# Slot attention in a decoder kernel: units written out, keys and values read in place, squares added by halves on VectorE

## The chip, the cores and the metric

One core of one Trainium2 chip runs the kernel. The metric is the device time of one execution in microseconds (us); lower is better. The kernel before took a median of 4944.0 us over three runs (4942.63 to 4946.26).

## The reference, cut to what matters

The program is a decoder of two layers over x of 4 x 1024 tokens x 256 channels in float32; six operators follow each other, each with a residual and a layer norm. The change lies in the fifth, slot attention: the 1024 tokens of each of the 4 batches are slots, the 77 context rows P are its inputs, and three rounds of the same update are made.

```python
k_proj = rmsnorm(P, input_norm_w) @ Wk.T
v_proj = rmsnorm(P, input_norm_w) @ Wv.T
for _ in range(3):
    sn = slots * rsqrt(mean(slots * slots, -1) + 1e-6) * slot_norm_w
    scores = einsum(sn @ Wq.T, k_proj) * D ** -0.5   # batch x slots x 77
    attn = softmax(scores, axis=-2)                  # over the slots
    attn = attn / (sum(attn, axis=-1) + 1e-6)
    updates = einsum(attn, v_proj)
    slots = gru_cell(updates, slots)                 # reset, update, new; sigmoid, sigmoid, tanh
x = layernorm(x + slots)
```

The GRU cell is r = sigmoid(xr + hr), z = sigmoid(xz + hz), n = tanh(xn + r hn), result (1 - z) n + z h, where the x parts come from the updates and the h parts from the slots.

## The kernel before, in words

Tokens lie on the free axis and channels on the 128 partitions, in two chunks (C = 2). Everything is float32. The stage before `slot_attention`'s units makes `keys` (the query weights are folded into them, so scores are one product of keys and slots) and `vals` (already multiplied with the input weights of the cell), for all four batches.

The work is cut into **units**: a unit is one batch in one round, so there are 12, numbered n = 4 r + b. Each unit has an attention (line 744 on TensorE, 810 on ScalarE, 864 on GpSimd, 911 on VectorE) and four cells (lines 768, 841, 872, 934), one for each half of the tokens (512 columns) and chunk of the channels. `schedule` (line 659) sets the order, the same on every engine: while unit n's cells run, the attention of the next unit a = n + 1 is made between them. Part 0 stands before cell 0, part 1 after cell 0, part 2 after cell 1, part 3 after cell 2. The attention of unit 0 is made ahead of all, without cells beside it. In each round three of the units are one hardware loop (`Fori`, line 673) on each engine, and the fourth is written out after it; inside the loop the batch is a register and slices are `bass.ds`.

A logical float32 product of 512 columns stands in the trace as two matmul records, so 92 records make one unit with its successor's attention: 6 + 3 products in each of four cells (72 records: lines 775, 786, 788), 4 for the mean of squares (8 records, line 751), 4 for the scores (8 records, line 758) and 2 for the mass, the sum over the context (4 records, line 765).

The lines that matter:

- **Part 0.** ScalarE squares the unit's slots, both chunks at once, into `ssq` (line 815). GpSimd copies the batch's keys into `key_b` (line 869).
- **Part 1.** TensorE sums the squares over the channels with `mean_w`, two chunks for each half (line 751), then makes the scores (line 758). ScalarE turns the mean into its inverse root by Ln and Exp (lines 822, 826), VectorE scales the scores and takes their maximum (lines 918 to 922).
- **Parts 2 and 3.** Exp and normalisation over the slots (lines 831, 925, 927), the mass on TensorE (line 765), its inverse (lines 837, 839), and `prob` on VectorE (line 932). `prob` is one buffer: its writing waits until all cells of the unit before have read it.
- **A cell.** TensorE: hidden part of the new gate (two products, line 775), then the reset gate (two of line 775, one of line 786 that reads `val_b` and `prob`), the update gate (the same), and the input part of the new gate (line 788). ScalarE: `hidden` (845), reset (848), update (850), new (853). VectorE: reset times hidden (940), the argument (944), the gated difference (948), the new slots (951). GpSimd: the difference of old slots and new (885). In the last round VectorE adds the finished slots of a batch to x (line 956), after cell 3.
- **The copies.** At cell 0 GpSimd waits until all products of the unit before are done, and copies the batch's values into `val_b` (line 877). It comes to this after the difference of cell 3 and the key copy, since its queue is in order. TensorE's first value product of the unit waits for it:

```python
if k == 0 and g == 0:
    pe.wait_ge(s["val_ready"], ONE + n + 1)
    pe.wait_ge(s["attn_normed"], ONE + n + 1)
pe.matmul(bank[g][:], val_b[:, rows[g]], prob[:, tx], start=False, stop=True)
```

Of the kernel before, what the change touches and what calls it, by code (L numbers as in the profile page):

```python
# [18 lines left out]
P = 128  # L19
# [3 lines left out]
W = 512  # L23
# [605 lines left out]
def slot_attention(nc, xf, io, mean_w, eps):  # L629
# [18 lines left out]
             "vals_done vals_copied ones_set key_ready val_ready carrier slots_square ms_done ms_ln srs_done scores_done scaled top_done "  # L648
# [6 lines left out]
    def half_tile(b, k):  # L655
        t, m = k // C, k % C
        return m, bass.ds(b * S + t * W, W)

    def schedule(eng, attention, cell):


        def unit(n, r, b, a, ra, ba):
            if a is not None:
                attention(0, a, ra, ba)
            for k in range(HALVES):
                cell(n, r, b, k)
                if a is not None:
                    attention(k + 1, a, ra, ba)
        for part in range(HALVES + 1):
            attention(part, 0, 0, 0)  # L670
        for r in range(ROUNDS):
            eng.sem_inc(s["carrier"], 1)
            with eng.Fori(0, B - 1) as b:
                unit(r * B + b, r, b, r * B + b + 1, r, b + 1)
            if r < ROUNDS - 1:
                unit(r * B + B - 1, r, B - 1, (r + 1) * B, r + 1, 0)
            else:
                unit(r * B + B - 1, r, B - 1, None, None, None)
# [15 lines left out]
    key_b, val_b = st.sb("key_b", [P, C, M]), st.sb("val_b", [M, G3])  # L694
    slots = [st.sb(f"slots{k}", [P, C, T]) for k in range(2)]
    ssq = st.sb("slot_square", [P, C, S])
# [13 lines left out]
    with nc.Block() as block:  # L710
        @block.tensor
        def _(pe):
# [31 lines left out]
            def attention(part, a, r, b):  # L744
                cur = current[r]
                if part == 1:
                    pe.wait_ge(s["slots_square"], ONE + a + 1)
                    pe.wait_ge(s["mass_ln"], ONE + TW * a)
                    for t in range(TW):
                        for c in range(C):  # L750
                            mm = pe.matmul(bank[4 + t][0:M, :], mean_w[:, 0:M], ssq[:, c, t * W:(t + 1) * W],
                                           start=c == 0, stop=c == C - 1)
                        mm.then_inc(s["ms_done"], 1)
                    pe.wait_ge(s["scaled"], ONE + TW * a)
                    pe.wait_ge(s["key_ready"], ONE + a + 1)
                    for t in range(TW):
                        for c in range(C):
                            mm = pe.matmul(bank[6 + t][0:M, :], key_b[:, c, :], cur[:, c, bass.ds(b * S + t * W, W)],
                                           start=c == 0, stop=c == C - 1)
                        mm.then_inc(s["scores_done"], 1)  # L760
                if part == 3:
                    pe.wait_ge(s["attn_done"], ONE + a + 1)
                    pe.wait_ge(s["ms_ln"], ONE + TW * (a + 1))
                    for t in range(TW):
                        pe.matmul(bank[4 + t][0:M, :], ones_m[:], attn[:, t * W:(t + 1) * W], start=True, stop=True) \
                            .then_inc(s["mass_done"], 1)

            def cell(n, r, b, k):
# [11 lines left out]
                for g, read in enumerate((s["reset_done"], s["update_done"])):  # L780
                    pe.wait_ge(read, ONE + j)
                    hidden(g, g, False)
                    if k == 0 and g == 0:
                        pe.wait_ge(s["val_ready"], ONE + n + 1)
                        pe.wait_ge(s["attn_normed"], ONE + n + 1)
                    pe.matmul(bank[g][:], val_b[:, rows[g]], prob[:, tx], start=False, stop=True).then_inc(s["cell_done"], 1)
                pe.wait_ge(s["arg_done"], ONE + j)
                pe.matmul(bank[3][:], val_b[:, rows[2]], prob[:, tx], start=True, stop=True).then_inc(s["cell_done"], 1)
# [4 lines left out]
        def _(act):  # L793
# [16 lines left out]
            def attention(part, a, r, b):  # L810
                if part == 0:
                    if r >= 1:
                        act.wait_ge(s["slots_done"], LATE + HALVES * (a - B + 1))
                    act.wait_ge(s["ms_done"], ONE + TW * a)
                    act.activation(ssq[:], current[r][:, :, bass.ds(b * S, S)], ACT.Square).then_inc(s["slots_square"], 1)
# [42 lines left out]
        def _(pool):  # L858
            pool.sem_inc(s["dif2_done"], LATE - ONE)
            pool.sem_inc(s["slots_done"], LATE - ONE)  # L860
            pool.wait_ge(s["keys_copied"], ONE + C)
            pool.wait_ge(s["vals_copied"], ONE + 2 * B)

            def attention(part, a, r, b):

                if part == 0:
                    pool.wait_ge(s["scores_done"], ONE + TW * a)
                    pool.sem_inc(s["carrier"], 1)
                    pool.tensor_copy(key_b[:], keys[:, :, bass.ds(b * M, M)]).then_inc(s["key_ready"], 1)
                    pool.wait_ge(s["key_ready"], ONE + a + 1)  # L870

            def cell(n, r, b, k):
                if k == 0:

                    pool.wait_ge(s["cell_done"], ONE + 4 * HALVES * n)
                    pool.sem_inc(s["carrier"], 1)
                    pool.tensor_copy(val_b[:], vals[:, bass.ds(b, 1), :].rearrange("p o x -> p (o x)")).then_inc(s["val_ready"], 1)
                    pool.wait_ge(s["val_ready"], ONE + n + 1)

# [4 lines left out]
                pool.sem_inc(s["carrier"], 1)  # L884
# [5 lines left out]
        def _(dve):  # L890
# [20 lines left out]
            def attention(part, a, r, b):  # L911
                if part == 1:
# [21 lines left out]
            def cell(n, r, b, k):  # L934
# [18 lines left out]
                if r == ROUNDS - 1 and k == HALVES - 1:  # L953
                    dve.wait_ge(s["slots_done"], LATE + HALVES * (n + 1))
                    row = bass.ds(b * S, S)
# [1939 lines left out]
```

## Time and profile before

| | |
|---|---|
| median of the three runs | 4944.0 us |
| the profiled execution: its own time | 4948.5 us |
| the profiled execution: its span, first to last instruction | 4946.7 us |
| slot attention, its units from the first cell to the last product | about 3238 to 3763 us of the span |
| TensorE busy / ScalarE / VectorE / GpSimd in the whole span | 81% / 40% / 65% / 10% |
| granted TensorE clock over the span | 0.838 |

How to read it: the profile's page gives sums over the whole span. The stage in question is some 525 us of it, so stretches of the trace are read by themselves. The granted clock is 1.0 at 2.4 GHz and 0.5 at 1.2 GHz. A row of the timeline merges neighbouring instructions of one kind; in brackets stands the idle time before it and what ended it. The ends of matmuls are modelled, so their pace is read from start to start.

### The profile page before, as it was taken

To read this page: it belongs to the slowest core of one execution; us is meant where nothing else is said; L and a number is where in the kernel's file an instruction comes from. 1 tells how busy PE (TensorE), PEld (TensorE's weight loads), DVE (VectorE), ACT (ScalarE), POOL (GpSimd) and SP (SyncE) were. 2 spreads that over 40 slices of the span, in tenths; PEclk is the share of its full clock that TensorE was granted. 3 is DMA by queue.
4 is the path that set the end of the run, shared out by engine and by line. 5 is a ranking of instruction groups with operands and counts; after the bars stand their busy time and mean duration, and the time that the engine had idled before them with its cause. 6 is when DMAs were issued, how large, how long until landed. Compare 5 with 4: busy or idle time off the path is not lost. (4 is left out here: it accounts for less than half of the span.)

```text
span 4946.7 us, 61437 instructions
## 1 busy us (share of the span) xinstructions
PE 4013.8 (81%) x18142; PEld 2726.8 (55%) x18142; DVE 3191.2 (65%) x7279; ACT 1967.5 (40%) x4207; POOL 503.2 (10%) x655
## 2 busy tenths in 40 slices
PE   6566666666576557779898999889998999999999
PEld 3444444454455343437676767533333777777776
DVE  4999999999999947956565656533335333333333
ACT  5344444444444215845343435455553111111112
POOL 1111111111111111010000000011111000000000
PEclk7576666666666658989899988899999999999999
DMA  0000000000000010010000000000003000000001
GB/s 20 6 9 9 7 7 8 9 7 8 9 7 7 7 45 26 0 34 1 1 1 1 1 1 1 22 0 0 0 0 128 9 1 9 9 9 9 9 5 64
DMA packets 53163, 62.87 MB, mean 13 GB/s; under 512 B 6335, under 2 KB 34545, under 8 KB 52160
## 3 DMA queue, kind: packets, MB, share of 16 engines
q1 hardware_dynamic: 50816, 58.99, 3.6%
q0 software_dynamic: 1024, 0.28, 0.2%
q8 instruction: 102, 1.67, 0.1%
q14 instruction: 133, 1.09, 0.1%
q10 hardware_dynamic: 1088, 0.84, 0.1%
HBM read 43.29 MB, written 16.25 MB: 12 GB/s over the span
## 5 line engine op out<-in xcount | busy, mean ns | idle before, releaser
L2646 DVE TENSOR_TENSOR mesa_far_products<-mesa_U 128x1760 f32<-128x1760 f32 (+3 forms) x224 | 401.7, 1793 | 0.0
L2654 DVE TENSOR_TENSOR mesa_far_products<-mesa_far_products 128x128 f32<-128x128 f32 (+22 forms) x656 | 398.6, 608 | 3.3
L1796 DVE TENSOR_REDUCE nsa_top<-nsa_scores 128x4 f32<-128x256 f32 (+2 forms) x384 | 181.8, 529 | 207.2 <-PE nsa_scores L1515 207.2
L2095 PE MATMUL mesa_bank<-mesa_identity,mesa_k_beta 128*128 128x128 f32 x64 | 21.0, 430 | 280.2 <-ACT mesa_solution L2245 280.2
L2137 PE MATMUL mesa_bank<-mesa_v,mesa_weights 128*128 128x16 f32 x1024 | 185.2, 323 | 74.8 <-DVE mesa_weights L2583 56.6
L2137 PEld LDWEIGHTS mesa_bank<-mesa_v,mesa_weights 128*128 128x128 f32 x1024 | 183.3, 272 | 110.5 <-DVE mesa_weights L2583 84.3
L2086 PE MATMUL mesa_bank<-mesa_kk,all_x 128*128 128x136 f32 x1024 | 206.0, 362 | 41.9 <-issue 34.0
L2070 PE MATMUL mesa_bank<-mesa_log_f_upto,mesa_after 128*128 128x512 f32 x256 | 226.1, 981 | 6.1 <-ACT all_x L2297 5.1
L2086 PEld LDWEIGHTS mesa_bank<-mesa_kk,all_x 128*128 128x128 f32 x1024 | 186.8, 261 | 61.7 <-issue 59.3
L2297 ACT ACTIVATE all_x<-mesa_bank 128x512 f32<-128x512 f32 x128 | 76.0, 597 | 358.3 <-DVE mesa_weights L2583 330.7
L1545 PE MATMUL nsa_out<-nsa_v_comp_before_tile,nsa_probT 128*128 128x34 f32 x1024 | 204.5, 283 | 2.9 <-ACT nsa_prob_selT L1633 2.9
L2154 PE MATMUL mesa_bank<-mesa_identity,mesa_o_normed 128*128 128x128 f32 x64 | 22.0, 448 | 225.8 <-POOL mesa_o_normed L2473 225.8
L1546 PE MATMUL nsa_out<-nsa_v_tile,nsa_probT 128*128 128x34 f32 x1024 | 205.1, 284 | 0.0
L509 ACT ACTIVATE ffn_hidden_b<-ffn_hidden_b,ffn_row_scales 128x256 f32<-128x256 f32 x128 | 65.0, 508 | 327.3 <-DVE ffn_hidden_b L567 327.3
L509 ACT ACTIVATE ffn_hidden_a<-ffn_hidden_a,ffn_row_scales 128x256 f32<-128x256 f32 x128 | 64.9, 507 | 323.1 <-DVE ffn_hidden_a L567 323.1
L2307 ACT COPY mesa_A<-mesa_bank 128x272 f32<-128x272 f32 x256 | 162.5, 635 | 75.0 <-PE mesa_bank L2086 71.4
L775 PE MATMUL slot_bank<-slot_slots,slot_whhT 128*128 (+1 forms) x384 | 187.1, 625 | 0.0
L1804 DVE TENSOR_TENSOR nsa_prob<-nsa_scores,nsa_top 128x256 f32<-128x256 f32 (+2 forms) x384 | 181.6, 528 | 4.4
L1545 PEld LDWEIGHTS nsa_out<-nsa_v_comp_before_tile,nsa_probT 128*128 128x128 f32 x1024 | 160.5, 198 | 39.7 <-issue 32.5
L2095 PEld LDWEIGHTS mesa_bank<-mesa_identity,mesa_k_beta 128*128 128x128 f32 x64 | 9.1, 200 | 287.3 <-issue 169.0
L1546 PEld LDWEIGHTS nsa_out<-nsa_v_tile,nsa_probT 128*128 128x128 f32 x1024 | 161.5, 199 | 0.0
L567 DVE TENSOR_TENSOR ffn_u<-ffn_u,ffn_bank 128x256 f32<-128x256 f32 x128 | 53.9, 421 | 164.9 <-PE ffn_bank L418 164.9
(489 smaller groups left out, 9956.6 us busy)
## 6 DMA issues: line engine op xcount, KB each, us to landing
x_out<-all_x SPq DMA_DIRECT2D x16, 512.0 KB, 7.5
all_x<-x_out SPq DMA_DIRECT2D x15, 512.0 KB, 7.2
mesa_x_chunk<-in_x SPq DMA_DIRECT2D x32, 128.0 KB, 2.5
mesa_x_residual<-in_x SPq DMA_DIRECT2D x32, 128.0 KB, 2.5
x_out<-mesa_wo_out SPq DMA_DIRECT2D x32, 128.0 KB, 2.2
x_out<-ffn_x_tile SPq DMA_DIRECT2D x7, 512.0 KB, 3.1
ffn_h_w<-in_h1T SPq DMA_DIRECT2D x3, 1024.0 KB, 11.3
ffn_h_w<-in_h2T SPq DMA_DIRECT2D x3, 1024.0 KB, 14.7
```

The source lines that it names most:

```text
L509: act.activation(out, src, ACT.Gelu, scale=sc[:, (2 + l) * CI + row:(2 + l) * CI + row + 1]).then_inc(done, 1)
L775: mm = pe.matmul(bank[q][:], whhT[:, c, rows[g]], cur[:, c, x], start=c == 0, stop=stop and c == C - 1)
L1545: pe_.matmul(out, pT[:, c % 2, 0, q], vcp_t[:, u, h, :], start=True, stop=False)
L1546: pe_.matmul(out, pT[:, c % 2, 1, q], v_t[:, u, h, :], start=False, stop=True)
L1796: dve.tensor_reduce(mx[:, u, r, :], S_[:, :, cols], AX.X, ALU.max).then_inc(s["max_done"], 1)
L1804: dve.tensor_tensor(dst[r], S_[:, :, cols], mx[:, u, r, :].unsqueeze(2).to_broadcast([P, G, cols.stop - cols.start]), ALU.subtract).then_i ...
L2070: pe.matmul(bk[d % 2][:], after[:], grouped(lfU[:], d), start=True, stop=False)
L2086: mm = pe.matmul(bk[2 + k % 2][:, e * TRI:(e + 1) * TRI], dec[:, u, q, d, j, :], kk[:, head(d, j), :], start=True, stop=True)
L2137: mm = pe.matmul(bk[7][:, h * DH:(h + 1) * DH], pm[:, d % 2, j * L:(j + 1) * L], vs[:, u, q, h * DH:(h + 1) * DH], start=d == 0 and j == 0 ...
L2307: act.copy(AY[:, u, 0:TRI, q * H + h0:q * H + h0 + 2].rearrange("p m e -> p e m"), src).then_inc(s["a_moved"], 1)
L2646: a = step(dve.tensor_tensor(far_p[:, 0:rows * size, :].rearrange("p (i j) s -> p i j s", i=rows), U[:, 0:rows, r:DH + 1, :], U[:, r, 0:ro ...
L2654: a = step(dve.tensor_tensor(far_p[:, 0:half * size, :], far_p[:, 0:half * size, :], far_p[:, (left - half) * size:left * size, :], ALU.add))
```

## The change

The hardware loop over three units becomes a Python loop, so all twelve units are written out on each engine and every slice is fixed. GpSimd no longer copies keys and values; TensorE's products read `keys` and `vals` where they lie. VectorE adds the two chunks of the squares into `sqsum` (128 x 1024) in part 0, after ScalarE's square, and TensorE's mean of squares is then one product for each half in place of two. The waits on `key_ready` and `val_ready` and the `carrier` increments go; `halves_added` comes. In VectorE's order the addition stands between cell 3 of the unit before (with its addition to x in the last round) and cell 0.

```diff
@@ -645,7 +645,7 @@
     vecs = st.sb("vectors", [P, 2 * C + 12])
     here = st.sem("inputs_here")
     names = ("bias_ready csq_done cms_done croot_done cinv_done pn_half pn_done kv_done kv_copied keys_done keys_copied "
-             "vals_done vals_copied ones_set key_ready val_ready carrier slots_square ms_done ms_ln srs_done scores_done scaled top_done "
+             "vals_done vals_copied ones_set slots_square halves_added ms_done ms_ln srs_done scores_done scaled top_done "
              "minus_done prob_done zinv_done attn_done mass_done mass_ln minv_done attn_normed hid_done reset_done update_done "
              "cell_done pre_done arg_done new_done dif_done dif2_done slots_done x_added").split()
     s = {n: st.sem(n) for n in names}
@@ -654,7 +654,7 @@
 
     def half_tile(b, k):
         t, m = k // C, k % C
-        return m, bass.ds(b * S + t * W, W)
+        return m, slice(b * S + t * W, b * S + (t + 1) * W)
 
     def schedule(eng, attention, cell):
 
@@ -669,8 +669,7 @@
         for part in range(HALVES + 1):
             attention(part, 0, 0, 0)
         for r in range(ROUNDS):
-            eng.sem_inc(s["carrier"], 1)
-            with eng.Fori(0, B - 1) as b:
+            for b in range(B - 1):
                 unit(r * B + b, r, b, r * B + b + 1, r, b + 1)
             if r < ROUNDS - 1:
                 unit(r * B + B - 1, r, B - 1, (r + 1) * B, r + 1, 0)
@@ -691,9 +690,8 @@
     kT, vT = st.sb("kT", [P, C, B * M]), st.sb("vT", [P, C, B * M])
     keys = st.sb("keys", [P, C, B * M])
     vals = st.sb("values", [M, B, G3])
-    key_b, val_b = st.sb("key_b", [P, C, M]), st.sb("val_b", [M, G3])
     slots = [st.sb(f"slots{k}", [P, C, T]) for k in range(2)]
-    ssq = st.sb("slot_square", [P, C, S])
+    ssq, sqsum = st.sb("slot_square", [P, C, S]), st.sb("square_sum", [P, S])
     srs = st.sb("slot_inverse", [M, S])
     score = st.sb("score", [M, S])
     prob = st.sb("prob", [M, S])
@@ -744,18 +742,15 @@
             def attention(part, a, r, b):
                 cur = current[r]
                 if part == 1:
-                    pe.wait_ge(s["slots_square"], ONE + a + 1)
+                    pe.wait_ge(s["halves_added"], ONE + a + 1)
                     pe.wait_ge(s["mass_ln"], ONE + TW * a)
                     for t in range(TW):
-                        for c in range(C):
-                            mm = pe.matmul(bank[4 + t][0:M, :], mean_w[:, 0:M], ssq[:, c, t * W:(t + 1) * W],
-                                           start=c == 0, stop=c == C - 1)
-                        mm.then_inc(s["ms_done"], 1)
+                        pe.matmul(bank[4 + t][0:M, :], mean_w[:, 0:M], sqsum[:, t * W:(t + 1) * W], start=True, stop=True) \
+                            .then_inc(s["ms_done"], 1)
                     pe.wait_ge(s["scaled"], ONE + TW * a)
-                    pe.wait_ge(s["key_ready"], ONE + a + 1)
                     for t in range(TW):
                         for c in range(C):
-                            mm = pe.matmul(bank[6 + t][0:M, :], key_b[:, c, :], cur[:, c, bass.ds(b * S + t * W, W)],
+                            mm = pe.matmul(bank[6 + t][0:M, :], keys[:, c, b * M:(b + 1) * M], cur[:, c, b * S + t * W:b * S + (t + 1) * W],
                                            start=c == 0, stop=c == C - 1)
                         mm.then_inc(s["scores_done"], 1)
                 if part == 3:
@@ -781,11 +776,10 @@
                     pe.wait_ge(read, ONE + j)
                     hidden(g, g, False)
                     if k == 0 and g == 0:
-                        pe.wait_ge(s["val_ready"], ONE + n + 1)
                         pe.wait_ge(s["attn_normed"], ONE + n + 1)
-                    pe.matmul(bank[g][:], val_b[:, rows[g]], prob[:, tx], start=False, stop=True).then_inc(s["cell_done"], 1)
+                    pe.matmul(bank[g][:], vals[:, b, rows[g]], prob[:, tx], start=False, stop=True).then_inc(s["cell_done"], 1)
                 pe.wait_ge(s["arg_done"], ONE + j)
-                pe.matmul(bank[3][:], val_b[:, rows[2]], prob[:, tx], start=True, stop=True).then_inc(s["cell_done"], 1)
+                pe.matmul(bank[3][:], vals[:, b, rows[2]], prob[:, tx], start=True, stop=True).then_inc(s["cell_done"], 1)
 
             schedule(pe, attention, cell)
 
@@ -811,8 +805,8 @@
                 if part == 0:
                     if r >= 1:
                         act.wait_ge(s["slots_done"], LATE + HALVES * (a - B + 1))
-                    act.wait_ge(s["ms_done"], ONE + TW * a)
-                    act.activation(ssq[:], current[r][:, :, bass.ds(b * S, S)], ACT.Square).then_inc(s["slots_square"], 1)
+                    act.wait_ge(s["halves_added"], ONE + a)
+                    act.activation(ssq[:], current[r][:, :, b * S:(b + 1) * S], ACT.Square).then_inc(s["slots_square"], 1)
                 if part == 1:
 
                     for t in range(TW):
@@ -858,30 +852,15 @@
         def _(pool):
             pool.sem_inc(s["dif2_done"], LATE - ONE)
             pool.sem_inc(s["slots_done"], LATE - ONE)
-            pool.wait_ge(s["keys_copied"], ONE + C)
-            pool.wait_ge(s["vals_copied"], ONE + 2 * B)
 
             def attention(part, a, r, b):
-
-                if part == 0:
-                    pool.wait_ge(s["scores_done"], ONE + TW * a)
-                    pool.sem_inc(s["carrier"], 1)
-                    pool.tensor_copy(key_b[:], keys[:, :, bass.ds(b * M, M)]).then_inc(s["key_ready"], 1)
-                    pool.wait_ge(s["key_ready"], ONE + a + 1)
+                pass
 
             def cell(n, r, b, k):
-                if k == 0:
-
-                    pool.wait_ge(s["cell_done"], ONE + 4 * HALVES * n)
-                    pool.sem_inc(s["carrier"], 1)
-                    pool.tensor_copy(val_b[:], vals[:, bass.ds(b, 1), :].rearrange("p o x -> p (o x)")).then_inc(s["val_ready"], 1)
-                    pool.wait_ge(s["val_ready"], ONE + n + 1)
-
                 m, x = half_tile(b, k)
                 j = n * HALVES + k
                 pool.wait_ge(s["new_done"], ONE + j + 1)
                 pool.wait_ge(s["dif2_done"], LATE + j - 1)
-                pool.sem_inc(s["carrier"], 1)
                 pool.tensor_tensor(dif[:, k % 2, :], current[r][:, m, x], new[:, k % 2, :], ALU.subtract).then_inc(s["dif_done"], 1)
 
             schedule(pool, attention, cell)
@@ -909,6 +888,10 @@
             dve.wait_ge(s["bias_ready"], ONE + 4)
 
             def attention(part, a, r, b):
+                if part == 0:
+                    dve.wait_ge(s["slots_square"], ONE + a + 1)
+                    dve.wait_ge(s["ms_done"], ONE + TW * a)
+                    dve.tensor_tensor(sqsum[:], ssq[:, 0, :], ssq[:, 1, :], ALU.add).then_inc(s["halves_added"], 1)
                 if part == 1:
                     dve.wait_ge(s["prob_done"], ONE + a)
                     for t in range(TW):
@@ -952,7 +935,7 @@
                                          in1=new[:, k % 2, :], op0=ALU.mult, op1=ALU.add).then_inc(s["slots_done"], 1)
                 if r == ROUNDS - 1 and k == HALVES - 1:
                     dve.wait_ge(s["slots_done"], LATE + HALVES * (n + 1))
-                    row = bass.ds(b * S, S)
+                    row = slice(b * S, (b + 1) * S)
                     dve.tensor_tensor(xf[:, :, row], xf[:, :, row], slots[r % 2][:, :, row], ALU.add).then_inc(s["x_added"], 1)
 
             schedule(dve, attention, cell)
```

## Rows read from the trace of the kernel before

**Rows 1.** Busy time by stretch: us, then each engine (instructions), clock, DMA share, GB/s.
```profile
3239.00:3283.98 44.98, 44.98 (x101) 18.66 (x99) 15.74 (x22) 26.07 (x33) 3.80 (x3) 0.96 0.00 0
3283.98:3328.50 44.52, 41.45 (x93) 17.12 (x92) 16.37 (x23) 23.18 (x31) 6.22 (x6) 0.96 0.00 0
3328.50:3374.75 46.25, 43.18 (x93) 17.74 (x92) 16.37 (x23) 23.23 (x31) 6.22 (x6) 0.93 0.00 0
3374.75:3419.30 44.55, 41.47 (x93) 17.09 (x92) 16.36 (x23) 23.19 (x31) 6.36 (x6) 0.96 0.00 0
...
3731.00:3763.00 32.00, 29.60 (x65) 12.64 (x64) 13.34 (x16) 10.16 (x16) 5.88 (x5) 0.95 0.00 0
...
3850.00:4900.00 1050.00, 1049.01 (x4193) 796.18 (x4192) 345.30 (x817) 184.34 (x322) 0.00 (x0) 1.00 0.02 7
```

**Rows 2.** Waits of TensorE from 3239 to 3763 us: total, times, longest.
```profile
PE slot_bank L786 <- POOL slot_val_b L877: 33.0, 11, 3.1
```

**Rows 3.** Timeline of cell 1 in unit 0: start, us, engine, line.
```profile
3255.64 3.60 PE L775 MATMUL slot_bank<-all_x,slot_whhT 128*128 x8
...
3259.07 1.02 PE L786 MATMUL slot_bank<-slot_prob,slot_val_b 77*128 77x512 f32 x2
```

**Rows 4.** Timeline where unit 0 ends and unit 1 begins.
```profile
3280.55 3.60 PE L775 MATMUL slot_bank<-all_x,slot_whhT 128*128 x8
...
3280.75 1.22 DVE L932 TENSOR_TENSOR slot_prob<-slot_attn,slot_mass_inverse 77x1024 f32<-77x1024 f32 x1 [4.93 <-PE slot_bank L788]
...
3281.90 0.68 DVE L940 SCALAR_TENSOR_TENSOR slot_reset_hidden<-slot_reset,slot_hidden 128x512 f32<-128x512 f32 x1
...
3282.72 0.75 DVE L944 SCALAR_TENSOR_TENSOR slot_new_argument<-slot_bank,slot_bias,slot_reset_hidden 128x512 f32<-128x512 f32 x1
...
3283.51 0.63 ACT L853 ACTIVATE slot_new<-slot_new_argument 128x512 f32<-128x512 f32 x1 [2.93 <-DVE slot_new_argument L944]
3284.05 1.90 ACT L815 ACTIVATE slot_slot_square<-all_x 128x2048 f32 x1
3284.42 1.26 POOL L885 TENSOR_TENSOR slot_difference<-all_x,slot_new 128x512 f32<-128x512 f32 x1 [10.15 <-ACT slot_new L853]
3285.64 0.30 POOL L869 COPY slot_key_b<-slot_keys 128x154 f32 x1
3285.72 0.77 DVE L948 SCALAR_TENSOR_TENSOR slot_gated_difference<-slot_update,slot_difference 128x512 f32<-128x512 f32 x1 [2.24 <-POOL slot_difference L885]
...
3286.27 0.90 POOL L877 COPY slot_val_b<-slot_values 77x768 f32 x1 [0.33 <-POOL slot_key_b L869]
3286.64 1.08 DVE L951 SCALAR_TENSOR_TENSOR slot_slots<-slot_gated_difference,slot_new 128x512 f32 x1
...
3287.22 1.94 PE L786 MATMUL slot_bank<-slot_prob,slot_val_b 77*128 77x512 f32 x2 [3.07 <-POOL slot_val_b L877]
...
3288.96 2.81 PE L775 MATMUL slot_bank<-all_x,slot_whhT 128*128 x4
...
3291.60 1.02 PE L786 MATMUL slot_bank<-slot_prob,slot_val_b 77*128 77x512 f32 x2
```

**Rows 5.** Timeline of cell 0 in unit 0: the same two VectorE operations without a GpSimd copy.
```profile
3252.02 0.69 DVE L948 SCALAR_TENSOR_TENSOR slot_gated_difference<-slot_update,slot_difference 128x512 f32<-128x512 f32 x1 [2.30 <-POOL slot_difference L885]
...
3252.87 0.69 DVE L951 SCALAR_TENSOR_TENSOR slot_slots<-slot_gated_difference,slot_new 128x512 f32 x1
```

**Rows 6.** Groups by line from 3195 to 3775 us: busy us, mean ns.
```profile
L956 DVE TENSOR_TENSOR all_x<-all_x,slot_slots (+1 forms) x4 | 9.2, 2292 | 0.4
...
L751 PE MATMUL slot_bank<-slot_slot_square,all_mean_w 128*77 128x512 f32 x96 | 44.9, 611 | 2.6 <-ACT slot_slot_square L815 2.6
```

**Rows 7.** Timeline ahead of the units: unit 0's own mean of squares and scores.
```profile
3222.61 5.29 PE L751 MATMUL slot_bank<-slot_slot_square,all_mean_w 128*77 128x512 f32 x8 [2.58 <-ACT slot_slot_square L815]
...
3227.74 3.60 PE L758 MATMUL slot_bank<-all_x,slot_key_b 128*77 128x512 f32 x8
```

**Rows 8.** Waits from 3195 to 3775 us: a queue that moves on to the next stage.
```profile
PE ln1b_mean L137 <- PEq L53: 9.8, 1, 9.8
```

## The prediction

> **What bounds the kernel now.** The busy time by stretch comes first. From 3239 to 3763 us the unit structure repeats, and each stretch of [rows 1] is one unit: 44.5 us, TensorE busy in 41.5 of them, no other engine above 26. Unit 0 (the first row) has TensorE busy all 44.98 us; the later ones have 3.07 us in which it is idle, and a granted clock of 0.96, so part of each unit runs at the lower level. A long TensorE stretch elsewhere holds 1.00 over 1050 us. The table of waits then names all that TensorE waited for in this stage: one thing, the copy of the values, 11 times, 33.0 us in total [rows 2]. The timeline gives the pace: eight records from 3255.64 to 3259.07, 0.429 us each [rows 3]. The 92 records of a unit take 39.4 us at that pace.
>
> The timeline of one boundary shows the rest [rows 4]. The last eight records before the wait start at 3280.55, so the next was due at 3283.98; it comes at 3287.22, 3.24 us late. The queue behind it: `prob` (3280.75), the argument of cell 3, the new gate (3283.51), GpSimd's difference of 1.26 us, its key copy, and only at 3286.27 the value copy of 0.90 us. Then the clock: six records (L786 x2, L775 x4) go from 3287.22 to 3291.60 in 4.38 us where the pace gives 2.57, so 1.81 us more, at the lower level after a stop of three microseconds. Unit 1 adds up: 39.4 + 3.24 + 1.81 = 44.5, as measured. TensorE's work, this wait and the clock that follows it are the whole unit.
>
> **Part 1: the value and key copies go.** The wait costs 33.0 us as listed, and from due start to real start 0.17 us more each time (3.24 against 3.07), 11 x 0.17 = 1.9: together **34.9 us**. The clock costs 11 x 1.81 = 19.9, and once more: the third row of [rows 1] is 46.25 against 44.55, 1.7 us of a clock that stayed low for longer, at 0.93. Together **21.6 us**. What is late next at that place is `prob`: 3280.75 + 1.22 = 3281.97, against a product due at 3283.98. It has 2.0 us to spare, and it doesn't depend on the copies. The fixed slices replace register slices on the sequencers, which TensorE's unbroken pace already hides: I take nothing for that.
>
> **Part 2: two products fewer in each mean of squares.** Line 751 has 96 records, eight a unit [rows 6]; four go. In the eleven units made beside cells TensorE is the bound, so 11 x 4 x 0.429 = **18.9 us**. The chains that hang on part 1 start from its end and have their length in cells, not in this product, so they aren't later than now relative to TensorE.
>
> **Part 3: VectorE's addition, a new wait in front of part 1.** Its price first. No row shows 128 x 1024 with two inputs in SBUF. The nearest are `prob`, 77 x 1024, 1.22 us [rows 4], and the addition to x, 128 x 2048, 2.29 us [rows 6]; halving the latter gives 1.15 and leaves out its fixed part. I take 1.22 and keep 1.15 to 1.3. Where it stands: after ScalarE's square (3284.05 + 1.90 = 3285.95) and after cell 3's last two operations. These start at 3285.72, when the difference is there, and now take 0.77 and 1.08 us beside GpSimd's copies; without a copy they take 0.69 each and start 0.85 apart [rows 5]. With the copies gone: 3285.72 + 0.85 = 3286.57, + 0.69 = 3287.26, the addition to about 3288.4 (neighbours on VectorE overlap by 0.07: 3280.75 to 3281.90 for 1.22 us). TensorE reaches part 1 after cell 0: 18 records from 3280.55, 7.72 us, so at 3288.27. It is stopped for about **0.1 us** in each of eight boundaries: 0.8 us, from nothing to 0.6 each as bounds. Behind the addition on VectorE stands cell 0: reset times hidden and the argument, done some 2 us later. The first product that needs this argument is the last of cell 1, over 12 us after part 1 begins.
>
> In the last round the addition to x (2.29 us) stands between. It does so in three boundaries; the last has no attention after it, so two count. 3287.26 + 0.15 + 2.29 = 3289.7, the halves done at 3290.9, TensorE stopped for about 2.5 us: **5.0 us**. Will the clock drop? The last unit now has 32.00 - 29.60 = 2.4 us idle and still a clock of 0.95 [rows 1], so I say yes, at 1.81 each: **3.6 us**, with 0 and 7 (two long ones of 1.81 + 1.7) as bounds.
>
> Contention: the addition reads two SBUF tiles, and GpSimd reads SBUF too. The row for such a meeting is the slots operation beside the value copy, 1.08 against 0.69, so 0.39 us; ten times that is 4 us. I take nothing, since the difference of cell 3 ends at 3285.7 and that of cell 0 starts after 3290. The Trainium skill (SBUF — State Buffer, "Who interferes with whom") speaks against this addition: a VectorE instruction with two SBUF inputs and a GpSimd one that reads SBUF exclude each other, and the later one blocks fully. By that rule a meeting would cost up to a whole difference, 1.26 us, and ten of them 12.6 us, which would put the time near 4890 (a rival below); the 0.39 in the row is only what was left of a shorter copy.
>
> **Ahead of the units** the addition is exposed once: 1.22 + about 0.06 of hand-over. The eight records took 3222.61 to 3227.74, 5.13 us [rows 7]; four at the lower pace of about 0.855 us (0.5 x the clock) take 3.4. That is 0.4 to 1.1 us less, the latter if the clock rises under way as it does now; I take **0.5**.
>
> **The sum.** 34.9 + 21.6 + 18.9 + 0.5 - 0.8 - 5.0 - 3.6 = **66.5 us**. The profiled execution took 4948.5 us (span 4946.7), so it would be 4882.0. It lies 4.5 above the median of the runs shown, and the forecast is against that median: 4944.0 - 66.5 = **4877.5 us**. A difference under 0.2% (10 us) couldn't be told from none here.
>
> **Rivals.**
> - *The new wait takes the clock down at every boundary.* If the addition comes 1.2 us later than I place it, the stop is 1.3 us, and a stop of that size may lower the clock. Eight more times (1.2 + 1.81) is 24 us: 4901.6. For it: the square, the difference and the addition all come within 2.5 us of each other. Against: cell 3's end on VectorE gets shorter, not longer. 8%.
> - *The two saved products don't pay.* If ScalarE or VectorE needs the time that TensorE used, 18.9 falls away: 4896.4. Against: ScalarE is busy 23 us of 44.5 [rows 1]. 6%.
> - *The addition meets GpSimd's difference.* If each of the ten had to wait out a whole difference, 1.26 us [rows 4], that is 12.6 us: 4890.1. Against: the gap between the two differences, above. 3%. The rule of the Trainium skill named above is this case.
> - *`prob` takes the wait over.* It stands at the same product, written only when the unit before is done. If it came 3 us later, the gain would be the products alone, some 15 us: 4929. Against: 2.0 us to spare, and no copy before it. 2%.
> - *Written-out code is slower.* Six units that are repeats of a loop body now become code met for the first time (n = 1, 2, 5, 6, 9, 10). The place is TensorE's queue at the start of a unit. The worst price in the trace is a queue's move to the next stage, 9.8 us [rows 8], and a long low clock of 3.5 behind it: 13.3 x 6 = 80, and 4944 - 66.5 + 80 = 4957.5, slower than before. It decides from 66.5 / 6 = 11.1 us a unit on. Against it: unit 3 is met for the first time today and takes 44.55 us, repeats take 44.52 and 46.25 [rows 1]. 3%.
> - *The change doesn't touch the bound* (the clock stays low for another reason): the 21.6 and nothing else is lost, 4899. 2%.
>
> The Trainium skill (Runtime: NRT & Kernel Launch, "Instruction fetch mechanics") holds that sequential code is fetched ahead and that a taken branch out of the two loaded pages stalls. By it written-out units would gain something on top; the equal unit times show nothing to be gained.
>
> **How the numbers follow.** The forecast case has 76%. Its own range is 4867 (no stops, no clock drop, 1.1 ahead, 3 us of luck in later stages) to 4888 (stops of 0.6 in eight, contention in ten). To hold 8 in 10 with my errors in mind I take in the case of the unpaid products: 4867 to 4897. Faster by over 0.2%: 0.96; within: 0.01; slower: 0.03.
>
> **What would show it.** Unit stretches of 37.8 us (88 records) with a clock of 1.00 for units 1 to 8; no wait of L786; 48 records of line 751; additions of 1.2 us whose end is followed by line 751 within 0.1; two stops of some 2.5 us, behind the additions to x. It would be wrong if unit stretches stayed over 39 us, if the clock in them stayed at 0.96, or if a wait on `prob` or on an engine's own queue stood where the value copy was.

## The result and the profile after

The changed kernel takes **4880.7 us** (median of four runs, 4878.82 to 4884.74) against 4944.44 before (four runs): ratio 0.9871, 95% interval 0.9856 to 0.9886. Measured once more (a1 below) the same kernel gave 4878.4 against 4944.5, 0.9867 (0.9848 to 0.9885). The forecast was 4877.5, which is 66.5 under the median of before; the medians differ by 63.7. The profiled executions, from which all that follows is read, took 4878.8 us (span 4876.8) against 4948.5, so 69.7 less.

The first view is again the busy time by stretch: us, then PE, PEld, DVE, ACT and POOL with their instructions, the granted clock, DMA share, GB/s.

```profile
3281.42:3319.21 37.79, 37.79 (x89) 15.99 (x88) 16.87 (x24) 22.98 (x31) 5.14 (x5) 1.00 0.00 1
...
3508.18:3545.97 37.79, 37.79 (x89) 15.99 (x88) 16.87 (x24) 22.98 (x31) 5.14 (x5) 1.00 0.00 0
...
3587.36:3630.00 42.64, 40.13 (x90) 16.35 (x88) 20.27 (x26) 23.44 (x31) 5.15 (x4) 0.96 0.00 1
...
3241.00:3587.00 346.00, 346.00 (x807) 146.55 (x806) 153.73 (x218) 210.57 (x274) 46.34 (x36) 1.00 0.00 0
```

A unit that took 44.5 us [rows 1] takes 37.8, TensorE busy in all of it at a clock of 1.00; 346 us pass without a gap. Only a unit with an addition to x at its boundary differs; the third row, a stretch a little longer than a unit, holds the first of the two. TensorE's waits from 3241 to 3700 us, where 33.0 us on the value copy stood [rows 2], and line 751's group, now line 748 with 48 records against 96 [rows 6]:

```profile
PE slot_bank L748 <- DVE slot_square_sum L894: 4.0, 2, 2.0
```

```profile
L748 PE MATMUL slot_bank<-slot_square_sum,all_mean_w 128*77 128x512 f32 x48 | 25.0, 645 | 7.9 <-DVE slot_square_sum L894 7.9
```

The timeline of the boundary between units 0 and 1, which answers to [rows 4]:

```profile
3277.98 1.22 DVE L915 TENSOR_TENSOR slot_prob<-slot_attn,slot_mass_inverse 77x1024 f32<-77x1024 f32 x1 [5.21 <-PE slot_bank L782]
...
3280.62 0.63 ACT L847 ACTIVATE slot_new<-slot_new_argument 128x512 f32<-128x512 f32 x1 [2.88 <-DVE slot_new_argument L927]
3281.14 1.02 PE L780 MATMUL slot_bank<-slot_prob,slot_values 77*128 77x512 f32 x2
3281.16 1.89 ACT L809 ACTIVATE slot_slot_square<-all_x 128x2048 f32<-128x2048 f32 x1
3281.33 1.28 POOL L864 TENSOR_TENSOR slot_difference<-all_x,slot_new 128x512 f32<-128x512 f32 x1 [10.01 <-ACT slot_new L847]
...
3282.65 0.69 DVE L931 SCALAR_TENSOR_TENSOR slot_gated_difference<-slot_update,slot_difference 128x512 f32<-128x512 f32 x1 [2.06 <-POOL slot_difference L864]
...
3283.37 0.69 DVE L934 SCALAR_TENSOR_TENSOR slot_slots<-slot_gated_difference,slot_new 128x512 f32<-128x512 f32 x1
...
3283.98 1.22 DVE L894 TENSOR_TENSOR slot_square_sum<-slot_slot_square 128x1024 f32<-128x1024 f32 x1
3284.59 1.02 PE L782 MATMUL slot_bank<-slot_prob,slot_values 77*128 77x512 f32 x2
...
3285.44 1.88 PE L748 MATMUL slot_bank<-slot_square_sum,all_mean_w 128*77 128x512 f32 x4
```

The product on the values starts as soon as its turn comes (3281.14), `prob` having ended at 3279.20. The halves are added at 3285.20 (3283.98 + 1.22) and their product is due at 3285.44: no stop, with some 0.2 us to spare. Behind an addition to x (2.29 us) there is one:

```profile
3586.44 2.29 DVE L939 TENSOR_TENSOR all_x<-all_x,slot_slots 128x2048 f32<-128x2048 f32 x1
3586.93 1.02 PE L782 MATMUL slot_bank<-slot_prob,slot_values 77*128 77x512 f32 x2
...
3588.65 1.22 DVE L894 TENSOR_TENSOR slot_square_sum<-slot_slot_square 128x1024 f32<-128x1024 f32 x1
...
3589.93 1.99 PE L748 MATMUL slot_bank<-slot_square_sum,all_mean_w 128*77 128x512 f32 x2 [1.98 <-DVE slot_square_sum L894]
```

### The profile page after: what moved, and what is told of

Read it like the earlier page. It is cut to its first block and busy times, and to the rows that moved or that the text cites. A ratio compares the mean times of both kernels' runs of the same rounds, so it can differ in the third digit from the quotient of the medians.

```text
span 4876.8 us, 60588 instructions
## 1 busy us (share of the span) xinstructions
PE 3978.9 (82%) x18094; PEld 2724.8 (56%) x18094; DVE 3197.0 (66%) x7291; ACT 1963.3 (40%) x4207; POOL 484.1 (10%) x631
## 3 DMA queue, kind: packets, MB, share of 16 engines
q0 software_dynamic: 1024, 0.28, 0.2%
## 5 line engine op out<-in xcount | busy, mean ns | idle before, releaser
L2078 PE MATMUL mesa_bank<-mesa_identity,mesa_k_beta 128*128 128x128 f32 x64 | 21.2, 434 | 272.9 <-ACT mesa_solution L2228 272.9
L770 PE MATMUL slot_bank<-slot_slots,slot_whhT 128*128 128x512 f32 x384 | 175.3, 592 | 0.0
```

Of the source, the lines that this page charges most:

```text
L770: mm = pe.matmul(bank[q][:], whhT[:, c, rows[g]], cur[:, c, x], start=c == 0, stop=stop and c == C - 1)
```

## The experiments

All kernels are measured in the same way on the starts of TensorE's records: **stage**, from the first product of slot attention to the last; **units**, from the first product of a cell to the last; **stops**, starts that come over 0.9 us later than the pace of 0.429; **slow**, the sum of smaller delays, which is the low clock and small stops (some 1.3 to 2 us of it fall ahead of the first stop; in e4 the column also holds its small stops of 0.39). The whole time scatters more than the stage: runs of the kernel before lay from 4932 to 4953 us over the three measurements, while the units are within 0.3 us in each pair of repeats. The stage outside its units is less steady: its part ahead of the first cell took 44.7 and 43.0 us in two executions of the changed kernel. e2, e3, e4, e6, e7 and e8 have one execution each, so of these only the trace is read and not the time. The diffs are excerpts; "..." stands for lines left out.

| kernel | stage | units | stops | slow |
|---|---|---|---|---|
| before | 569.0 | 523.3 | 34.8 (11) | 23.5 |
| changed | 498.4 | 453.7 | 4.3 (2) | 3.2 |
| e1 two products, no addition | 510.9 | 467.4 | 0 | 2.3 |
| e2 halves added alone | 561.6 | 516.0 | 34.8 (11) | 35.1 |
| e3 written out alone | 564.8 | 519.1 | 32.3 (11) | 21.8 |
| e4 copies into two buffers | 506.1 | 461.2 | 5.4 (2) | 9.6 |
| e5 addition to x later | 494.2 | 447.7 | 0 | 1.5 |
| e6 one wasted addition | 503.9 | 457.6 | 9.5 (10) | 1.9 |
| e7 two wasted additions | 531.0 | 483.2 | 22.1 (10) | 14.9 |
| e8 written out, halves, copies kept | 534.5 | 488.2 | 32.7 (11) | 9.4 |
| e9 is e2 again | 562.2 | 516.0 | 34.8 (11) | 35.1 |
| a1 is the changed kernel again | 496.4 | 453.4 | 4.3 (2) | 2.9 |
| a2 is e5 again | 492.5 | 447.8 | 0 | 1.5 |

**The wait without the saved products (e1).**

```diff
-  dve.tensor_tensor(sqsum[:], ssq[:, 0, :], ssq[:, 1, :], ALU.add).then_inc(s["halves_added"], 1)
...
-  pe.matmul(bank[4 + t][0:M, :], mean_w[:, 0:M], sqsum[:, t * W:(t + 1) * W], start=True, stop=True)
+  for c in range(C):
+      mm = pe.matmul(bank[4 + t][0:M, :], mean_w[:, 0:M], ssq[:, c, t * W:(t + 1) * W], start=c == 0, stop=c == C - 1)
```

> The changed kernel with the squares added on TensorE again (two products for each half) and no addition on VectorE: units written out, keys and values in place. Read by the stage's length, first to last product of slot attention: 569.0 us before, 498.4 changed. My theory: wait and clock make 56.5, the products 18.9, and the two stops behind the additions to x vanish (5.9 back, ScalarE's square is done early): some 512, at a clock of 1.00 in all units. Rival (TensorE isn't the bound of a unit, the saved products don't pay): 498 to 500. Rival (part of the gain came from the addition): over 516.

The stage takes 510.9, 58.1 less than before, and the kernel 0.9884 of before (0.9867 to 0.99). A stretch of 460 us has no gap:

```profile
3240.00:3700.00 460.00, 460.00 (x1071) 193.68 (x1070) 189.60 (x268) 261.24 (x343) 60.50 (x47) 1.00 0.00 0
```

The units lose 55.9 of the 58.1: 34.8 of stops and 21.2 of low clock, where the sum had 56.5; the other 2.3 lie ahead of the first cell. In the changed kernel the products bring 12.5 on top (13.7 in the units): 18.9, less the stops and the clock behind the additions to x.

**The halves alone (e2, e9).** The kernel before with VectorE's addition and one product for each half; loop, copies and their wait stay.

```diff
+  if part == 0:
+      dve.wait_ge(s["slots_square"], ONE + a + 1)
+      dve.wait_ge(s["ms_done"], ONE + TW * a)
+      dve.tensor_tensor(sqsum[:], ssq[:, 0, :], ssq[:, 1, :], ALU.add).then_inc(s["halves_added"], 1)
...
```

> The kernel before, loops and GpSimd copies kept, with VectorE's addition of the halves and one product for each half. My theory: the value copy stays what TensorE waits for, 11 times some 3.2 us and 1.8 of clock behind each, and only the products go: 569.0 - 18.9 - 0.5 = 549.6 us for the stage. Rival (with the copies in place the addition comes too late in front of part 1, since the slots operation takes 1.08 beside the copy): a second stop of 0.3 to 1 us in each boundary, 552 to 560. Rival (the product saving only pays without the wait): 565 or more.

> The kernel before with the halves added on VectorE and nothing else, run again and timed. If the long low clock is its lasting behaviour: stage 560 to 563 again and a time 5 to 10 us under that of before. If it was the chance of one execution: stage near 550, time 19 under.

My number of 549.6 for e2 was wrong: the stage takes 561.6, and in e9 562.2, which is the 560 to 563 that I had named there for a lasting behaviour. Timed over ten runs the kernel isn't told from before (0.9991, 0.998 to 1.0002; the medians differ by 4.5 us, where I had expected 5 to 10). No rival of e2 described it either: the stops are the same 34.8 us, and no product waits for the addition. What grew is the low clock, by 11.6 us. Three units of e9:

```profile
3304.40:3348.70 44.30, 41.22 (x89) 17.11 (x88) 17.42 (x24) 23.14 (x31) 6.22 (x6) 0.92 0.00 0
3348.70:3393.00 44.30, 41.22 (x89) 17.17 (x88) 17.41 (x24) 23.12 (x31) 6.38 (x6) 0.92 0.00 0
3393.00:3437.30 44.30, 41.34 (x89) 17.13 (x88) 17.54 (x24) 23.06 (x31) 6.30 (x6) 0.92 0.00 1
```

Four records fewer than before, the same length within 0.3 us, and a clock of 0.92 for 0.96 [rows 1]. Behind nine of the eleven stops some eight records now run slower, not five or six:

```profile
3351.95 2.08 PE L784 MATMUL slot_bank<-slot_prob,slot_val_b 77*128 77x512 f32 x2 [3.08 <-POOL slot_val_b L875]
3353.82 3.62 PE L773 MATMUL slot_bank<-all_x,slot_whhT 128*128 128x512 f32 x4
...
3357.23 1.59 PE L784 MATMUL slot_bank<-slot_prob,slot_val_b 77*128 77x512 f32 x2
```

From 3351.95 to 3358.66 eight records take 6.71 us where the pace gives 3.43.

**Written out alone (e3).** The kernel before, its loop unrolled and its slices fixed.

```diff
-  eng.sem_inc(s["carrier"], 1)
-  with eng.Fori(0, B - 1) as b:
+  for b in range(B - 1):
...
```

> The kernel before with its units written out and all slices fixed, the two GpSimd copies and the two products kept. My theory: the wait for the value copy remains (a few tenths shorter at most, as GpSimd has no registers to compute) with the clock behind it: the stage takes 565 to 570 us. Rival (the loop's branches and register slices are what costs): 540 or less. Rival (code met for the first time costs): over 575, with idle time of TensorE that no other engine ended.

```profile
PE slot_bank L785 <- POOL slot_val_b L874: 30.5, 11, 2.9
```

```profile
3286.30:3330.60 44.30, 41.47 (x93) 17.10 (x92) 16.48 (x23) 23.15 (x31) 6.50 (x6) 0.96 0.00 0
```

The stage is 564.8, just under the lower end that I gave. Nothing else than the copy is waited for, so code met for the first time costs nothing that TensorE feels. The stops shrink by 0.24 each. The timeline of e8 (below) has the same fixed slices and shows where: GpSimd's difference starts 0.07 us after the new gate ends (3445.98 to 3446.05), where the loop had 0.28 (3284.14 to 3284.42 [rows 4]), and the new gate itself comes 0.04 earlier against TensorE. GpSimd also comes to its value copy sooner, 1.60 us after the start of the difference where the loop had 1.85, but this second quarter is lost again, since the copy then takes 1.17 us for 0.90 (e4 shows why).

**All but the reading in place (e8).** e3 with e2's addition.

```diff
-  with eng.Fori(0, B - 1) as b:
+  for b in range(B - 1):
...
+      dve.tensor_tensor(sqsum[:], ssq[:, 0, :], ssq[:, 1, :], ALU.add).then_inc(s["halves_added"], 1)
```

> Everything of the change but the reading in place: units written out, VectorE adds the halves, GpSimd's copies and the wait for them kept. The kernel with the written-out units alone had 33 of stops and 1.8 of low clock behind each, stage 564.8; the one with the added halves alone had its low clock last for eight records (3.35 us more) in place of five or six (1.8), in nine of eleven boundaries, so that only 7.4 of 18.9 us came through. If that was chance of that run or came from the loops: 564.8 - 18.9 - 0.5 = 545. If a stop of three microseconds in a unit shortened by four records makes the low clock last longer, as there: 9 x 1.55 = 14 more, 559, unit stretches of 44.2 us again.

Neither: 534.5, below both numbers. The stops are e3's, 3.0 us each (the last 2.6), but behind eight of the eleven the clock doesn't fall at all:

```profile
3404.90:3445.80 40.90, 38.06 (x89) 15.92 (x88) 17.52 (x24) 23.10 (x31) 6.57 (x6) 1.00 0.00 0
```

```profile
3445.35 0.63 ACT L850 ACTIVATE slot_new<-slot_new_argument 128x512 f32<-128x512 f32 x1 [2.88 <-DVE slot_new_argument L942]
...
3446.05 1.27 POOL L879 TENSOR_TENSOR slot_difference<-slot_slots,slot_new 128x512 f32<-128x512 f32 x1 [10.01 <-ACT slot_new L850]
3447.28 0.31 POOL L865 COPY slot_key_b<-slot_keys 128x154 f32<-128x154 f32 x1
3447.36 0.77 DVE L946 SCALAR_TENSOR_TENSOR slot_gated_difference<-slot_update,slot_difference 128x512 f32<-128x512 f32 x1 [2.05 <-POOL slot_difference L879]
3447.65 1.17 POOL L872 COPY slot_val_b<-slot_values 77x768 f32<-77x768 f32 x1
...
3448.87 1.12 PE L783 MATMUL slot_bank<-slot_prob,slot_val_b 77*128 77x512 f32 x2 [2.84 <-POOL slot_val_b L872]
3449.83 1.88 PE L772 MATMUL slot_bank<-slot_slots,slot_whhT 128*128 128x512 f32 x4
```

The product after a stop of 2.84 us runs at full pace. The same stop, a quarter of a microsecond longer, cost 3.35 us of clock in e9. So the low clock isn't a fixed price of a stop of three microseconds; of e8 there is one execution, in which this held for eight boundaries. In the stage the same addition is worth 7 us on the loop kernel (e2, e9), 30 on the written-out one (564.8 to 534.5) and 12.5 as the last step (e1 to changed).

**The copies without their wait (e4).** The changed kernel, GpSimd copying at the old place into two buffers each.

```diff
+  pool.tensor_copy(key_b[a % 2][:], keys[:, :, b * M:(b + 1) * M]).then_inc(s["key_ready"], 1)
...
+  pool.wait_ge(s["cell_done"], ONE + 4 * HALVES * (a - 1))
+  pool.tensor_copy(val_b[a % 2][:], vals[:, b, :]).then_inc(s["val_ready"], 1)
```

> The changed kernel, but GpSimd still copies keys and values at the old place into two buffers each, so nobody waits for a copy; the copies run beside VectorE's last two operations of cell 3 and its addition. My theory: what cost was the wait, not the copying. The slots operation takes 1.08 again and the addition ends 0.47 later, 0.2 us of which the changed kernel has to spare: ten stops more or longer by 0.3 to 0.5, stage 501 to 503. Rival (the copies don't touch VectorE): 498.4. Rival (GpSimd's read excludes an instruction with two SBUF inputs for its whole length): the addition itself is held up by up to 0.9, 505 to 510.

```profile
3218.76 0.82 POOL L861 COPY slot_val_b<-slot_values 77x768 f32<-77x768 f32 x1 [38.94 <-ACT slot_values L803]
...
3281.42 0.77 DVE L943 SCALAR_TENSOR_TENSOR slot_gated_difference<-slot_update,slot_difference 128x512 f32<-128x512 f32 x1 [2.05 <-POOL slot_difference L876]
3281.60 1.29 POOL L869 COPY slot_val_b<-slot_values 77x768 f32<-77x768 f32 x1
...
3282.23 1.20 DVE L946 SCALAR_TENSOR_TENSOR slot_slots<-slot_gated_difference,slot_new 128x512 f32<-128x512 f32 x1
...
3283.35 1.21 DVE L906 TENSOR_TENSOR slot_square_sum<-slot_slot_square 128x1024 f32<-128x1024 f32 x1
...
3284.61 1.94 PE L749 MATMUL slot_bank<-slot_square_sum,all_mean_w 128*77 128x512 f32 x4 [0.22 <-DVE slot_square_sum L906]
```

Copying costs much less than waiting for the copy did. The addition itself is untouched at 1.21 us but starts later, since the slots operation takes 1.20 where it takes 0.69 alone. Eight stops of 0.39 and two of 2.72 follow (0.58 more each), as expected in kind. The stage of 506.1 exceeds my 501 to 503 because the clock fell behind both long stops, 2.8 us more of it. It falls into the range of the second rival, but not by its path: the addition isn't the operation that is held up.

The rows show how the meeting goes. The copy starts while the gated difference has 0.59 us to run (3281.60 to 3282.19), and takes 1.29 us where it takes 0.82 with nothing beside it (3218.76): 0.47 longer. The slots operation starts 0.66 us before the copy's end and is 0.51 longer. With a shorter overlap the price is less: 0.48 us in e8 makes the copy 0.35 longer (1.17), 0.22 in [rows 4] 0.08 (0.90). So whichever comes later is longer by what the earlier one still has to run, less 0.12 to 0.15 us. By the rule that I had weighed (the Trainium skill, SBUF — State Buffer, "Who interferes with whom") these two instructions exclude each other, and the trace agrees, also in size. What is paid is the rest of the instruction that came first; a meeting that costs a whole difference of 1.26 us occurs in no run here.

**What else stands on VectorE there (e5, a1, a2).** The addition to x of a finished batch goes behind cell 0 of the next unit.

```diff
-  if r == ROUNDS - 1 and k == HALVES - 1:
+  last = n == ROUNDS * B - 1 and k == HALVES - 1
+  if last or r == ROUNDS - 1 and b > 0 and k == 0:
+      q = n if last else n - 1
...
```

> The changed kernel with the addition to x of a finished batch moved on VectorE from the end of cell 3 to the end of the next unit's cell 0, so the addition of the halves doesn't stand behind it. My theory: the two stops of 2.14 us and the one low clock behind them (1.6) go: stage 498.4 - 5.9 = 492.5 us, the clock 1.00 through all twelve units. Rival (the addition to x now delays the scores' scaling and something waits for that): a new stop in cell 1 or at the mass, 494 or more.

> The changed kernel again, beside the next one on the same chip: some 4881 us, stage 498 to 500 with two stops of 2.14 and a clock that falls behind none, one or both of them.

> The changed kernel with the addition to x behind the next unit's cell 0: no stop in the units, 4.3 us less and up to 3.6 us of clock: 4 to 8 us under the changed kernel.

Both stops are gone, and 435 us in one stretch have no gap:

```profile
3245.00:3680.00 435.00, 435.00 (x1014) 184.38 (x1014) 197.22 (x276) 257.94 (x339) 58.91 (x47) 1.00 0.00 0
```

The units take 447.7 and 447.8 against 453.7 and 453.4, so 6 us less. The whole stage is 4 us shorter in both pairs. In e5 it was 1.7 over my number, all of it ahead of the units, where the clock lay lower; the repeat has 492.5. In time: 4874.4 us (0.9854, 0.9838 to 0.987), and beside the changed kernel on one chip 4872.2 against 4878.4 (0.9856, 0.9839 to 0.9873, against 0.9867, 0.9848 to 0.9885). The stage shows the gain plainly; the two intervals of the whole time overlap.

**What a late addition costs (e6, e7).** e5 with one or two additions more, into a tile that nobody reads.

```diff
+  dve.wait_ge(s["waste_done"], ONE + 1 * a + 0)
+  dve.tensor_tensor(waste[:], ssq[:, 0, :], ssq[:, 1, :], ALU.add).then_inc(s["waste_done"], 1)
```

> The one above, with the addition of the halves made once more into a tile that nobody reads, ahead of the real one: 1.15 us more on VectorE in front of part 1. My theory: the place has 0.18 us to spare, so each of ten boundaries stops TensorE for 0.97: 492.5 + 9.7 = 502.2 us if the clock stays at its upper level. Rival of the prediction (such a stop lowers the clock at every boundary): 1.8 more each, 520. If more than 1 us is to spare: 493.

> The same with two such wasted additions: stops of some 2.2 us in ten boundaries, which is the size that lowered the clock behind one of two additions to x in the changed kernel. Stops alone: 492.5 + 22 = 515 us. With the clock low behind half of them: 524; behind all: 533.

```profile
3289.30:3328.10 38.80, 38.01 (x89) 15.92 (x88) 17.99 (x26) 22.98 (x31) 5.15 (x4) 1.00 0.00 0
```

e6 has ten stops of 0.95 to 0.96, so of the 1.15 added 0.2 was to spare, and the clock stays at 1.00 behind each: the stage of 503.9 is near my 502.2. e7 has ten stops of 2.21. Two neighbouring units of it:

```profile
3320.00:3361.70 41.70, 39.66 (x89) 16.34 (x88) 19.29 (x27) 23.05 (x31) 5.11 (x4) 0.96 0.00 0
3361.70:3401.80 40.10, 38.06 (x89) 15.92 (x88) 19.26 (x27) 23.02 (x31) 5.12 (x4) 1.00 0.00 1
```

Behind seven of its ten equal stops the clock fell (1.6 to 1.8 us, once 3.1), behind three it didn't. Its units take 35.5 us more than e5's: 22.1 of stops, 13.4 of clock. The stage of 531.0 lies between my numbers for half of the stops (524) and all of them (533).

## Why the prediction came out

- **What bounds the kernel.** TensorE's work, the wait for the value copy and the low clock: right. With the wait gone (e1) a unit has no gap and a clock of 1.00.
- **The wait, 34.9 us.** Measured 34.8 from start to start; all of it went. `prob` stayed 2 us ahead of its product, as placed.
- **The clock, 21.6 us.** In the changed kernel it came back whole, since no stop stands in units 1 to 8. But the step assumed that a stop of three microseconds has a price in clock, 1.81 us each. That is the assumption that failed: 0 (seven stops of 3.0 us in e8), 1.81 (all of e3, most of the kernel before) and some 3.35 (nine stops of 3.1 to 3.3 us in e9) were seen. It did no harm here only because the changed kernel has no such stop left; that the forecast was near is in this term no proof of the price.
- **The products, 18.9 us.** 48 records less, and paid in full at an unbroken pace (e1's 92 records a unit to 88). That they are a term of their own, whatever else is changed, was wrong: alone they bring 7 us of the stage and no difference in time that could be told.
- **The small stop, 0.8 us.** None came: 0.2 us to spare where I had 0.1 too little. The gated difference starts 1.51 us after the first value product's due time (3281.14 to 3282.65), where [rows 4] have 1.74 (3283.98 to 3285.72), mostly because GpSimd's difference follows the new gate 0.2 us sooner, as in e3; and the slots operation starts 0.72 after it, where [rows 5] gave 0.85. I had taken fixed slices to be worth nothing; on this chain of small waits they are worth 0.2 us at GpSimd and 0.1 at each pair on VectorE.
- **Behind the additions to x, 5.0 us, and the clock, 3.6.** Measured 4.3 and 1.6: two stops of 2.14, and the clock fell behind one of the two, in both profiles of the changed kernel, once the first and once the second.
- **Ahead of the units, 0.5.** The stage's part before the first cell took 44.7 us for 45.7, so 1.0, but 0.9 of it had come before the values were made, where only the clock fell otherwise. From there on 0.1 is left: the addition is exposed for 1.3 as placed, and the four saved records bring 1.4, since the scores behind them (line 753, 4.63 us against 3.60 in [rows 7]) still ran in part at the low clock. The 0.5 was luck.
- **The sum.** 569.0 - 498.4 = 70.6 in the stage for 66.5: 0.8 (small stops) + 0.7 (shorter long ones) + 2.0 (one low clock fewer) + 0.5 (ahead) make 4.0 of the 4.1. The medians of the whole time differ by 63.7, so they hit 66.5 no better than their scatter of some 6 us within one kernel allows.
- **The rivals.** The new wait taking the clock down: stops of 0.95 don't (e6), stops of 2.2 do in seven of ten (e7). Products that don't pay: not in the changed kernel. The meeting with GpSimd: doesn't happen there; where another GpSimd operation meets VectorE's chain it costs 0.4 in eight boundaries and 0.6 in two (e4). Written-out code that is slower: no support for it. By what I cited of the Trainium skill (Runtime: NRT & Kernel Launch, "Instruction fetch mechanics") sequential code is fetched ahead; the trace agrees as far as it can show, as in the twelve units of e3 TensorE waits for nothing but the copy. The extra gain of written-out units that I had denied exists, but as 0.24 us a boundary on GpSimd's and VectorE's own queues, and whether a fetch or the register work made it wasn't separated.

What stays open is why the low clock behind nearly the same stop lasts zero, five or eight records. In e2 and e9 it repeats unit by unit; in the changed kernel it fell behind one of two equal stops, and not behind the same one in both executions. The runs don't show what picks it.

## What to carry to other kernels

Where a tuned engine stops once in every repetition, look at what the clock does behind the stop and don't price it as a constant: the sums held where the stop was gone (e1) or where the units kept their length (e3), and missed by 10 to 12 us where the stop stayed in a shorter unit (e2, e8). Judge an edit in such a stage together with its neighbours, since the same edit was worth 7, 30 or 12.5 us of the stage by what stood beside it. And when work moves to an engine with time to spare, ask what already stands in that engine's order at the place where the result is due: the two stops that were left came from an addition that nobody waited for, and moving it took 6 us more off the units and 4 off the stage.

## What the hardware showed that I hadn't expected

- The granted clock after a stop doesn't follow the stop's length alone: none of ten stops of 0.95 us lowered it, seven of ten of 2.2 us did (e7), three of eleven of 2.6 to 3.0 us (e8), all eleven of 2.3 to 3.0 us in the kernel whose units take 44.3 us (e3).
- A unit with four records less kept its length of 44.3 us, because the clock stayed at its lower level for eight records, 6.71 us, behind nine of the eleven stops (e9).
- A float32 operation of VectorE with two inputs in SBUF and a GpSimd copy in SBUF go one after the other: where the earlier one still ran for 0.22, 0.48 and 0.59 us, the copy took 0.08, 0.35 and 0.47 us longer than its 0.82 (before, e8, e4), and in e4 the slots operation, begun 0.66 us before the copy's end, 0.51 longer than its 0.69.
